# The context of batches 2 and 3: maxima in tiles 3 and 5, scaling by ScalarE and all rounding in tiles 4 and 6

## What was changed

The maxima and the lane step of batches 2 and 3 move from tiles 4 and 8 to tiles 3 and 5, and the loads of their context with them. ScalarE scales all four chunks in tiles 4 and 6 (two ahead of the hi part of the hidden row of the tile before, two behind the SiLU of the first pair); GpSimd's scaling goes away. VectorE masks two chunks ahead of the output of tile t-1 and z_lo of tile t+1, and two behind them, as it does in tile 2 for batch 1. GpSimd rounds all four in one row. In the queue of SyncE the transposes of the first two chunks stand ahead of zT_hi and zT_lo of the next tile, and those of the other two behind them.

```diff
@@ -243,7 +243,7 @@
         w_summed, w_lane, w_hi_done, w_ready = sem("w_summed"), sem("w_lane"), sem("w_hi_done"), sem("w_ready")
         up_back_done = sem("up_back_done")
         ctx_maxed, ctx_lane = sem("ctx_maxed"), sem("ctx_lane")
-        ctx_scaled_dve, ctx_scaled_act, ctx_scaled_pool = sem("ctx_scaled_dve"), sem("ctx_scaled_act"), sem("ctx_scaled_pool")
+        ctx_scaled_dve, ctx_scaled_act = sem("ctx_scaled_dve"), sem("ctx_scaled_act")
         ctx_mask, ctx_round_dve, ctx_round_pool = sem("ctx_mask"), sem("ctx_round_dve"), sem("ctx_round_pool")
         turned0, kept0, turned1, kept1 = sem("turned0"), sem("kept0"), sem("turned1"), sem("kept1")
         hT_in = [sem("hT_hi_in"), sem("hT_lo_in")]
@@ -285,18 +285,14 @@
         def ctx_turns(t):
 
 
-            j, b = t % NB, t // NB
-            c = (b + 1) * NB
-            if b + 1 >= B:
+            if t % 2 or not 0 < t // 2 < B:
                 return [], []
-            if j == 1 and b > 0:
-                return [], [c, c + 1]
-            if j == 2:
-                return ([], [c + 2, c + 3]) if b > 0 else ([c, c + 1], [c + 2, c + 3])
-            return [], []
+            c = t // 2 * NB
+            return [c, c + 1], [c + 2, c + 3]
 
         def ctx_lanes_in(t):
-            return t % NB == 0 and t > 0 and t // NB + 1 < B
+
+            return (t + 1) // 2 if t in (3, 5) else 0
 
         def uses0():
 
@@ -319,7 +315,7 @@
                 if t == 1:
                     out += [("x", 2), ("flip_w", 4), ("spread_w", 4)] + lane("w", 5) + lane("ctx", 1)
                 if ctx_lanes_in(t):
-                    out += lane("ctx", t // NB + 1)
+                    out += lane("ctx", ctx_lanes_in(t))
             return out
 
         USES = [uses0(), uses1()]
@@ -495,10 +491,9 @@
             wait_ready(sp, 7)
             wait_first_tile(sp, 7)
             for t in range(TILES):
-                j, b = t % NB, t // NB
-                if j == 0 and b + 1 < B:
+                if t in (0, 3, 5):
                     for k in range(NB):
-                        load_ctx(b + 1, k)
+                        load_ctx((t + 1) // 2 if t else 1, k)
                 if 3 <= t + 2 < TILES:
                     load_x(t + 2)
                 if t >= 1:
@@ -508,8 +503,6 @@
                 if t >= 2:
                     store(t - 1)
                 early, late = ctx_turns(t)
-                if t % NB == 2 and t > 2:
-                    early, late = late[:1], late[1:]
                 if t == 2:
                     turn_z(3)
                 for c in early:
@@ -542,15 +535,6 @@
 
             nc.gpsimd.tensor_tensor(rstd[:], ones[:, 0:1], minus_half[:], ALU.pow).then_inc(made, 1)
 
-            def scale_ctx(c):
-
-                pool.wait_ge(ctx_lane, CTX_LANE * (c // NB + 1))
-                k = c % NB
-                c4 = lambda a: a.rearrange("p (c n) -> p c n", c=KC)
-                nc.gpsimd.tensor_tensor(c4(ctx_in[:, k]), c4(ctx_in[:, k]),
-                                        ctx_mul[:, k].unsqueeze(2).to_broadcast([P, KC, P]), ALU.mult
-                                        ).then_inc(ctx_scaled_pool, 1)
-
             def round_ctx(c):
 
                 k = c % NB
@@ -623,27 +607,15 @@
             mix_parts(0, 2)
 
             for t in range(1, TILES):
-                b = t // NB
                 front, ahead = t + 1 < TILES, t + 2 < TILES
                 early, late = ctx_turns(t)
                 mix_parts(t - 1, 3)
-                if t % NB == 1 and 0 < b < B - 1:
-                    for c in range((b + 1) * NB, (b + 2) * NB):
-                        scale_ctx(c)
-                if t % NB == 2 and b > 0:
-                    for c in late[:1]:
-                        round_ctx(c)
                 if front:
                     rstd2_of(t + 1)
                 mix_parts(t, 0)
                 if ahead:
                     rstd_of(t + 2)
-                for c in early:
-                    round_ctx(c)
-                for c in late[:1]:
-                    if t % NB == 1 or b == 0:
-                        round_ctx(c)
-                for c in late[1:]:
+                for c in early + late:
                     round_ctx(c)
                 mix_parts(t, 1)
                 if ahead:
@@ -826,18 +798,24 @@
                 front, ahead = t + 1 < TILES, t + 2 < TILES
                 if t == 1:
                     keep_x(2)
+                early, late = ctx_turns(t)
                 silus(t, -1)
                 keep_weight(t)
                 if t == 1:
                     sum_w(DOWN)
+                if t > 2:
+                    for c in early:
+                        scale_ctx(c)
                 h_hi(t - 1)
                 if t == 1:
                     split_w(9)
                 silus(t, 0)
                 if t == 2:
                     norm2(3)
-                    for c in range(NB, 2 * NB):
+                    for c in early:
                         scale_ctx(c)
+                for c in late:
+                    scale_ctx(c)
                 if t == 1:
                     split_w(10)
                 abs_shared(t)
@@ -1174,8 +1152,8 @@
                 if t == 1:
                     third[1] = lambda: route(2)
                 if lanes_now:
-                    third[1] = lambda: flip_ctx(t // NB + 1)
-                    third[5] = lambda: spread_ctx(t // NB + 1)
+                    third[1] = lambda: flip_ctx(lanes_now)
+                    third[5] = lambda: spread_ctx(lanes_now)
                 pair(t, 2, second)
                 if front:
                     pair(t, 3, third)
@@ -1236,10 +1214,8 @@
                 ch = Chain(dve, ctx_mask, CTX_MASKS, c)
                 if c < 2:
                     dve.wait_ge(ctx_scaled_dve, c + 1)
-                elif c < 2 * NB:
+                else:
                     dve.wait_ge(ctx_scaled_act, c - 1)
-                else:
-                    dve.wait_ge(ctx_scaled_pool, c - 2 * NB + 1)
                 if c >= 2:
                     wait_ctx_rounded(dve, c - 2)
                 mask(ch, ctx_in[:, k], ctx_m[:, k % 2])
@@ -1605,7 +1581,7 @@
             lo_w(8)
 
             for t in range(1, TILES):
-                j, b, s, u = t % NB, t // NB, t - 1, t + 1
+                s, u = t - 1, t + 1
                 front, ahead, lanes_now = u < TILES, t + 2 < TILES, ctx_lanes_in(t)
                 early, late = ctx_turns(t)
                 if t == 1:
@@ -1630,9 +1606,6 @@
                 if t == 1:
                     lane_chain = lane_w(5)
                 combine(t, -1)
-                if b > 0:
-                    for c in late:
-                        mask_ctx(c)
                 if front:
                     attention(u, 2, 3)
                     stats2(u)
@@ -1662,14 +1635,13 @@
                 if t == 1:
                     lo_w(10)
                     combine(1, 1)
-                if b == 0:
-                    for c in late:
-                        mask_ctx(c)
+                for c in late:
+                    mask_ctx(c)
                 if ahead:
                     quantise_x(t + 2)
                 if lanes_now:
                     for k in range(NB):
-                        max_ctx((b + 1) * NB + k)
+                        max_ctx(lanes_now * NB + k)
                 if t > 1:
                     combine(t, 1)
                 if t == 1:
@@ -1677,12 +1649,12 @@
                 if front:
                     top_chain = largest(u)
                 if lanes_now:
-                    ctx_chain = lane_ctx(b + 1)
+                    ctx_chain = lane_ctx(lanes_now)
                 if not front:
                     split_shared(shared_chain)
                 combine(t, 2)
                 if lanes_now:
-                    scales_ctx(ctx_chain, b + 1)
+                    scales_ctx(ctx_chain, lanes_now)
                 if front:
                     pick(top_chain, u)
                 if t == 1:
```

## The program it belongs to

```python
def quant_dequant_weight_128x128(w):          # the context of a batch: [E, N, K]
    wb = w.reshape(E, N // BLK, BLK, K // BLK, BLK)
    amax = jnp.max(jnp.abs(wb), axis=(2, 4), keepdims=True)
    safe = jnp.maximum(amax, W_EPS)
    q = (wb * (FP8_MAX / safe)).astype(jnp.float8_e4m3fn)
    return (q.astype(jnp.float32) * (safe / FP8_MAX)).reshape(E, N, K)
...
x = x + einsum('emk,enk->emn', quant_dequant_act_1x128(layernorm(x)), quant_dequant_weight_128x128(ctx))
xt = layernorm(x)
probs = softmax(xt @ w_router); topk_p, topk_idx = top_k(probs, 4)
basis = silu(xt @ w_gate) * (xt @ w_up)        # 8 bases of 256 columns
out = sum over the four experts of coeff * (mix_sel @ basis) @ w_down
out = out + silu(xt @ shared_w_gate) * (xt @ shared_w_up) @ shared_w_down
x = x + out
```

## The kernel as it stood

| what | value |
|---|---|
| time, median of 3 runs | 575.52 us |
| profiled execution: time, span | 575.0 us, 573.2 us |
| PE busy | 533.3 us (93%) |
| DVE busy | 397.1 us (69%) |
| ACT busy | 235.5 us (41%) |
| POOL busy | 202.3 us (35%) |

### One profiled run, no edit

One profiled execution on the slowest core, in us unless ns is written; L12 is line 12 of the kernel. 1 busy time (PEld: TensorE's weight loads), 2 busy tenths in 40 slices (PEclk: granted clock), 3 DMA queues, 4 the chain that ended last, 5 costly groups with the idle time before them and its releaser, 6 DMA issues.

```text
span 573.2 us, 7855 instructions
## 1 busy us (share of the span) xinstructions
PE 533.3 (93%) x2576; PEld 254.2 (44%) x2576; DVE 397.1 (69%) x1123; ACT 235.5 (41%) x345; POOL 202.3 (35%) x236
## 2 busy tenths in 40 slices
PE   0269999989899999999999999999999999999997
PEld 0134444434444444444444444444444444444445
DVE  6998899898875777777574777776664747463322
ACT  4679886427243342433333332423234333423210
POOL 2521153626714134735314134735223141311111
PEclk9999999999999999999999999999999999999999
DMA  8724522022423123222123211223211301111110
GB/s 280 288 92 146 184 92 34 14 48 59 68 58 109 30 48 82 56 55 55 42 52 101 53 42 28 56 55 56 55 38 28 65 27 31 46 27 38 29 38 18
DMA packets 68184, 39.05 MB, mean 68 GB/s; under 512 B 55216, under 2 KB 55984, under 8 KB 68144
## 3 DMA queue, kind: packets, MB, share of 16 engines
q1 hardware_dynamic: 68144, 38.56, 25.8%
HBM read 21.24 MB, written 4.19 MB: 44 GB/s over the span
## 4 chain that ended last, share of the span: by engine, by line
PE 70%; DVE 9%; POOL 3%; issue 3%; ACT 2%; DMA 1%; SPq 1%; DVEq 0%; POOLq 0%; ACTq 0%
PE up L1032 28%; PE gate L1032 28%; PE even L1062 9%; DVE x L1307 2%; PE odd L1014 1%; DVE gate_up L1524 1%; PE even L954 1%; PE odd L954 1%; DVE down_lo L1524 1%; DVE part L1399 1%; DVE ctx_m L1229 1%; ACT down_hi L677 0%; POOL ctx_q L565 0%; POOL hid L603 0%; DVE hid L1391 0%
## 5 line engine op out<-in xcount | busy, mean ns | idle before, releaser
L1032 PE MATMUL gate<-gate_up,zT_hi 128*128 128x512 f16 x592 | 176.1, 379 | 0.4 <-ACT silu L746 0.4
L1032 PE MATMUL up<-gate_up,zT_hi 128*128 128x512 f16 x592 | 176.1, 379 | 0.0
L746 ACT ACTIVATE silu<-gate,w_back 128x512 f32<-128x512 f32 x74 | 50.6, 685 | 183.0 <-PE gate L1032 182.4
L1032 PE MATMUL up<-gate_up,zT_lo 128*128 128x512 f16 x296 | 112.2, 379 | 0.0
L1032 PE MATMUL gate<-gate_up,zT_lo 128*128 128x512 f16 x296 | 112.2, 379 | 0.0
L1032 PEld LDWEIGHTS gate<-gate_up,zT_hi 128*128 128x128 f16 x592 | 57.8, 100 | 66.1 <-ACT silu L746 0.9
L1399 DVE SCALAR_TENSOR_TENSOR part<-up,coef,silu 128x256 f32<-128x256 f32 x126 | 55.0, 478 | 44.0 <-PE up L1032 39.3
L1032 PEld LDWEIGHTS up<-gate_up,zT_hi 128*128 128x128 f16 x592 | 57.1, 98 | 63.3
L606 POOL TENSOR_TENSOR hid<-hid,part 128x256 f32<-128x256 f32 x47 | 34.5, 733 | 133.5 <-DVE part L1399 133.4
L590 POOL TENSOR_TENSOR gain<-var,minus_half 128x1 f32<-128x1 f32 x16 | 8.8, 548 | 130.6 <-DVE neg_mean L1321 130.6
L1032 PEld LDWEIGHTS up<-gate_up,zT_lo 128*128 128x128 f16 x296 | 29.0, 98 | 34.9
(11 more groups left out here) (211 smaller groups left out, 816.1 us busy)
## 6 DMA issues: line engine op xcount, KB each, us to landing
ctx_in<-in_ctx SPq DMA_DIRECT2D x16, 256.0 KB, 4.0
x_in<-in_x SPq DMA_DIRECT2D x16, 256.0 KB, 2.9
out<-y_out SPq DMA_DIRECT2D x15, 256.0 KB, 2.2
stage<-in_L_ffn_w_gate SPq DMA_DIRECT2D x2, 1024.0 KB, 7.9
stage<-in_L_ffn_w_up SPq DMA_DIRECT2D x2, 1024.0 KB, 5.0
stage<-in_L_ffn_shared_w_gate SPq DMA_DIRECT2D x1, 1024.0 KB, 8.1
stage<-in_L_ffn_shared_w_up SPq DMA_DIRECT2D x1, 1024.0 KB, 9.1
ctx_qT<-in_L_ffn_w_up SPq DMA_DIRECT2D x1, 1024.0 KB, 12.7
```

The lines of the kernel that those rows point to most:

```text
L746: nc.scalar.activation(silu[:, k % 2, :], gate_ps[k % 2][:], ACT.Silu, scale=w_back[:, n:n + 1] if t else 1.0 / LN_GAIN).then_inc(silu_don ...
L1032: mm = nc.tensor.matmul(ps[:], zT[a][:, t % 2, kc, :], wgu[:, n - 1 + i, w, kc, :], start=(m == 0), stop=(m == 3 * KC - 1))
```

## Expected

TensorE was taken to set the time after the start, other engines counting only where it waits. Stalls of 6.1 us in and 0.5 us out gave +5.6 on 575.5, or 581.1 us, range 577.8 to 584.5.

## Timing with the edit

Change in run time: +1.8%.

The changed kernel takes 585.91 us (median of 4 runs, 584.54 to 587.5) where the kernel before takes 575.34 us (574.88 to 576.2): ratio 1.0183, 95% interval 1.0152 to 1.0214. The profiled execution took 587.5 us with a span of 585.7 us, beside 575.0 and 573.2 before, so the two traces differ by 12.5 us and the medians by 10.6: the profiled execution was the slowest of the four.

The account below looks back on a forecast made before the run.

Parts of the forecast that it names:

- The direction: Whole kernel: slower by over 0.2% at chance 0.88, within 0.2% at 0.07, faster by over 0.2% at 0.05.
- Two masks ahead of the attention sums in tiles 6 and 10 cost 0.5 us, and this goes away.: Tiles 6 and 10 of the kernel before: the down projection's waits behind two VectorE masks go away, 0.5 us out.
- In tiles 4 and 6 zT waits in SyncE's queue behind two context transposes and their roundings, so the router waits.: SyncE's queue, tiles 4 and 6: roundings end at about 206.5 us, router starts at 211.5 instead of 208.44 in tile 4.
- ScalarE's early scaling and slowed masks may add 0.5 us before the roundings.: Tile 4, after GpSimd's rstd at 200.5 us: scaling delaying the hi part, and masks beside busy GpSimd, may add 0.5 us.
- The router waits 3.1 us in each tile.: Tiles 4 and 6: TensorE stands 3.1 us at the router in tile 4, tile 6 likewise, 6.1 us in together.
- TensorE loses just the time that it stands.: Tiles 4 and 6: only standing time was counted as coming in, 6.1 us.
- Later links have room.: Behind the router's wait: rounding of x moves back some 4 us, but its next-tile consumer moves with the stall; nothing added.

## Afterwards

### Why the prediction was wrong

It forecast 581.1 us in a range of 577.8 to 584.5; measured were 585.91. The direction and the wait in the queue were right. The wait was taken too short, and the clock that falls behind it had no term at all. With the measured waits alone, 7.4 us in and 0.5 out, the sum would have been 582.4 us, inside the range; the clock takes it out.

- *Two masks ahead of the attention sums in tiles 6 and 10 cost 0.5 us, and this goes away.* Right. The waits of the down projection for VectorE went from 1.3 us in three to 0.8 us in one.
- *In tiles 4 and 6 zT waits in SyncE's queue behind two context transposes and their roundings, so the router waits.* Right, and the main cause. With zT issued ahead of them in both tiles the changed kernel took 580.15 us instead of 585.91; and with this order alone put into tiles 5 and 9 of the kernel before, that kernel took 583.69 us instead of 575.45. One transpose ahead instead of two brought the waits from 3.94 and 3.46 us down to 1.39 and 0.38.
- *ScalarE's early scaling and slowed masks may add 0.5 us before the roundings.* Somewhat too much, and harmless. GpSimd was through with its rstd 7.9 us before TensorE came to the router in the kernel before (200.53 against 208.44), and 7.65 us in the changed one (202.47 against 210.12), so 0.26 us were added. With ScalarE's first two scalings put behind the hi part of the hidden row the kernel took 585.71 us, the same within the noise.
- *The router waits 3.1 us in each tile.* Too small: 3.94 and 3.46 us, together 1.2 us more. In tile 4 the two roundings took 5.98 us (202.44 to 208.42), not 5.4: the first step of each was 1.55 and 1.71 us beside a busy VectorE, where 1.35 was counted. From their end to the issue of zT_lo it was 3.07 us, not 2.4.
- *TensorE loses just the time that it stands.* This is the step that failed most: the sum had no term for the clock. In the changed kernel the granted clock was 0.50 in the 6 us after the wait in tile 4 and 0.61 in the 4 us from 284 us, behind the wait in tile 6. The same matmuls took 3.10 us more in tile 4 and 1.85 in tile 6 than at full clock. With the waits of 7.4 us that is 12.35 us, where the two traces differ by 12.5. The wait of 2.06 us in tile 2 of the kernel before had been followed by full clock, and the new ones were priced as if they would be, too.
- *Later links have room.* Right for the rounding of x in the changed kernel, wrong for VectorE's combining of gate and up, which the prediction didn't name; that cost nothing as long as the router's wait was there. With zT issued first in tiles 4 and 6, the up matmuls of the last pair wait 2.2 and 1.7 us for the combining, and 4.7 us of loss stay. The combining stands behind the last two masks and the quantising of x, and beside GpSimd's roundings the second step of a mask took 1.37 us where its median was 0.43 in the kernel before. With zT first and the chunks spread over two tiles a batch the kernel took 574.13 us, with ScalarE still scaling all of them: this second limit comes with the crowding in one tile. Which of the crowded steps weighs most isn't shown.

The Trainium skill states the slow masks as a rule ("SBUF — State Buffer", Who interferes with whom): VectorE and GpSimd share one pair of ports; where an operation of VectorE uses both of its ports, as a mask's tensor_scalar can, whoever issues first locks the other out for the whole instruction. The trace fits: three steps of masks in tile 4 of the changed kernel took 1.48, 1.37 and 1.38 us and ended at 207.29, 208.70 and 210.45 us, each 0.3 us after the rounding step of GpSimd beside it (207.01, 208.42 and 210.16).

The main cause of the 10.6 us is thus the order in one in-order queue: a transpose that TensorE needs soon was put behind two that wait for GpSimd. In the profiled execution this is 7.4 us of waits and 4.95 us of clock that fell behind them. With the order put right 5.8 of the 10.6 us go. The other 4.7 stay, because waits for VectorE's combining (3.9 us) and for x_qT (1.2 us more) had been hidden behind the router's.

### What to carry to other kernels

Before moving work between tiles, read the in-order queues, not only the engines: whatever waits in a queue holds back all behind it, so what the critical engine needs next goes first, and what is needed three tiles later goes last. Price a wait of TensorE with the clock that may fall behind it, here up to 3.1 us for a wait of 3.9. And removing the wait that ends last shows the next one, which was hidden: here 4.7 of 10.6 us stayed when the queue's order was put right.

### What the runs showed of the hardware

The clock's fall isn't a fixed price. In the kernel before with both context transposes of tiles 5 and 9 put ahead of zT, TensorE waited 3.14 us in tile 5 (to 243.80 us) and 3.13 us in tile 9 (to 374.28 us). It kept full clock after the first, and had 0.82 and 0.75 at the end of the second and behind it. The rows give start and end, length, busy us of PE, PEld, DVE, ACT and POOL with the number of instructions, the granted clock, the share of the DMA engines and GB/s:

```profile
244.00:248.00 4.00, 4.00 (x29) 2.11 (x27) 2.94 (x13) 1.78 (x3) 0.60 (x2) 1.00 0.25 37
...
373.00:377.00 4.00, 2.72 (x19) 1.56 (x20) 1.49 (x7) 0.46 (x2) 1.74 (x2) 0.82 0.40 67
377.00:381.00 4.00, 4.00 (x16) 1.57 (x15) 2.09 (x7) 1.59 (x3) 1.45 (x2) 0.75 0.19 67
```

Even the short wait of tile 2 wasn't always followed by full clock. In the kernel with zT issued first and the chunks of a batch spread over two tiles, the profiled run, with 575.63 us the slowest of nine, shows a lower clock behind its 2.06 us:

```profile
140.00:144.00 4.00, 3.01 (x14) 1.18 (x12) 3.93 (x5) 3.69 (x5) 3.56 (x3) 1.00 0.40 110
144.00:148.00 4.00, 2.94 (x17) 1.86 (x18) 3.86 (x8) 0.00 (x0) 1.92 (x3) 0.65 0.72 89
```

The kernel before kept full clock behind the same wait:

```profile
140.00:148.00 8.00, 5.94 (x38) 2.94 (x36) 7.80 (x13) 2.88 (x4) 5.49 (x5) 1.00 0.57 100
```
